# Audio tower, mix stage: the score banks' two head pairs in opposite phase

**Profiler page.** How to read it: one execution, slowest core, us unless ns; L and a number is a source line. 1 busy time by engine, 2 the same in 40 slices (tenths; PEclk the granted TensorE clock), 3 DMA queues, 4 the chain that set the end, 5 groups by cost and what they waited for, 6 DMA issues and landing times. The chain is left out here.

```text
span 2265.0 us, 48322 instructions
## 1 busy us (share of the span) xinstructions
PE 2022.6 (89%) x18131; PEld 1350.4 (60%) x18131; DVE 1243.2 (55%) x2010; ACT 1075.5 (47%) x2528; POOL 614.2 (27%) x1292
## 2 busy tenths in 40 slices
PE   3999999999999879998849999996699999899985
PEld 2777777777777658886625555553244454545443
DVE  4666666656665445553442333334356777676675
ACT  1565556555566433332224444443245555555544
POOL 1334434344433200001902333332000112121223
PEclk8999999999999979998658999998699999999995
DMA  2000000000000010000000000000000000000000
GB/s 77 20 10 11 12 17 9 10 10 19 10 0 1 1 35 1 0 0 1 1 0 1 2 0 0 0 1 1 1 2 1 2 4 5 3 7 2 5 4 14
DMA packets 16936, 16.98 MB, mean 7 GB/s; under 512 B 11550, under 2 KB 13406, under 8 KB 16798
## 3 DMA queue, kind: packets, MB, share of 16 engines
q1 hardware_dynamic: 16798, 15.19, 2.3%
HBM read 13.09 MB, written 2.10 MB: 7 GB/s over the span
## 5 line engine op out<-in xcount | busy, mean ns | idle before, releaser
L461 PE MATMUL pc<-cv_h,cv_ws 128*128 128x512 f32 x2112 | 558.0, 410 | 10.3 <-POOL cv_h L337 10.2
L461 PEld LDWEIGHTS pc<-cv_h,cv_ws 128*128 128x128 f32 x2112 | 387.6, 192 | 110.0 <-POOL cv_h L334 9.6
L638 DVE SCALAR_TENSOR_TENSOR cv_h<-pa,cv_h 128x512 fp32r<-128x512 f32 x256 | 164.7, 684 | 39.9 <-ACT cv_h L526 39.9
L1885 DVE TENSOR_REDUCE mx_mx<-mx_pS 128x8 f32<-128x1024 f32 x128 | 150.8, 1220 | 63.3 <-PE mx_pS L1610 61.3
L805 PE MATMUL ml_p<-ml_z1s,ml_w2s 128*128 128x512 f32 x768 | 180.3, 394 | 0.0
L805 PEld LDWEIGHTS ml_p<-ml_z1s,ml_w2s 128*128 128x128 f32 x768 | 144.3, 189 | 30.0
L526 ACT ACTIVATE cv_h<-pa 128x512 fp32r<-128x512 f32 x256 | 138.0, 589 | 49.2 <-PE pa L415 32.4
L540 ACT ACTIVATE tok<-pt 128x128 f32<-128x128 f32 x448 | 118.0, 280 | 80.6 <-PE pt L427 80.6
L320 POOL CAST cv_h<-cv_h 128x508 fp32r<-128x508 f32 x64 | 38.9, 607 | 415.5 <-DVE cv_h L638 415.5
L1740 ACT ACTIVATE mx_exT<-mx_pS 128x1024 f32<-128x1024 f32 x128 | 124.0, 1021 | 48.3 <-PE mx_pS L1625 48.1
L533 ACT ACTIVATE tok<-pc,cv_bc 128x512 f32<-128x512 f32 x112 | 77.2, 689 | 118.3 <-PE pc L461 118.3
(11 more groups left out here) (273 smaller groups left out, 4029.2 us busy)
## 6 DMA issues: line engine op xcount, KB each, us to landing
cv_xw<-x SPq DMA_DIRECT2D x16, 512.0 KB, 3.5
out<-tok SPq DMA_DIRECT2D x16, 128.0 KB, 2.0
weights<-mlp_w SPq DMA_DIRECT2D x1, 1024.0 KB, 7.5
feat<-w SPq DMA_DIRECT2D x1, 512.0 KB, 5.8
feat<-w SPq DMA_DIRECT2D x2, 256.0 KB, 6.4
weights<-masks SPq DMA_DIRECT2D x1, 512.0 KB
weights<-ffq SPq DMA_DIRECT2D x1, 320.0 KB
weights<-mlp_w SPq DMA_DIRECT2D x1, 256.0 KB, 5.0
```

The source lines that it names most:

```text
L461: m = pe.matmul(pc[:, b, :], ws[:, a, first_tap[kind] + k, :], src[k][:, c], start=(at == 0), stop=(at == total - 1))
L638: dve.scalar_tensor_tensor(phases0(buf, LO, q), windows0(q), 0.0, phases0(buf, HI, q).bitcast(F32), ALU.max, ALU.subtract).then_inc(s_a0fr ...
L1885: dve.tensor_reduce(mx[:, :, :].rearrange("p e (n c) -> p n e c", c=HP)[:, ns, :, DH], pS[:, ns, :].rearrange("p n (e t) -> p n e t", e=NE ...
```

**Old kernel.**

| | us |
|---|---|
| time, median of 3 runs | 2263.34 (2257.06 to 2266.88) |
| profiled execution, its own time | 2267.53 |
| span of its profile | 2265.0 |
| TensorE matmuls busy | 2022.6 (89%) |
| VectorE busy | 1243.2 (55%) |
| ScalarE busy | 1075.5 (47%) |
| busy from 1800 to 1900 us, inside the mix stage: TensorE, VectorE, ScalarE | 94.03, 70.65, 56.24 |

**Computes.**

```python
q = jnp.einsum('bnsd,neod->bneso', sx, wq)
k = jnp.einsum('bnsd,nod->bnso', sx, wk)
v = jnp.einsum('bnsd,nod->bnso', sx, wv)
causal = jnp.where(jnp.tril(jnp.ones((s, s), bool)), 0.0, -jnp.inf).astype(x.dtype)
scores = jnp.einsum('bnesd,bntd->bnest', q, k) * d ** 0.5 + causal
att = jax.nn.softmax(scores, axis=-1)
qkv = jnp.einsum('bnest,bntd->bnesd', att, v)
qkv = jnp.where(pad[:, :, None], 0.0, qkv)
out = jnp.transpose(qkv, (0, 1, 3, 2, 4)).reshape(b, nh, s, ne * d)
gs = jax.nn.softmax(jnp.einsum('bnsf,nef->bnse', out, gate_w) + gate_b[None, :, None, :], axis=-1)
mixed = jnp.einsum('bnsed,bnse->bnsd', out.reshape(b, nh, s, ne, d), gs)
...
```

**Patch.** The four banks are treated as two pairs. The opening slot of step j computes the first scores of item j for heads 0 and 1 and, in turn with them, the transposed scores of item j-2 for heads 2 and 3. The closing slot, after the gating product, computes the transposed scores of item j-1 for heads 0 and 1 and the first scores of item j for heads 2 and 3. The transposed scores go expert by expert, 128 columns each, where one matmul took 512 columns. VectorE takes one maximum after each slot, and ScalarE one exponential after each. `qA` gets two buffers and `exT` two for heads 0 and 1. On TensorE the product with v moves behind the closing slot and slot "b", and the transposes of the maxima behind slot "d". On VectorE `qA` of the step before comes first; four groups of small operations stay between the maxima, with two more (`second`, `gate_share`), and the masked output `om` moves behind the second maximum. The order of the k and q pieces changes.

```diff
-    KX, KSX, KK, KQ, KV = 0, 1, 2, 3, 7
+    KX, KSX, KQ, KK, KV = 0, 1, 2, 6, 7
...
-        qA = tmp("qA", [P, NE, P])
-        exT = tmp("exT", [P, NH, BANK])
+        qA = [tmp(f"qA{i}", [P, NE, P]) for i in range(2)]
+        exT = [tmp("exT_first", [P, 2, 2, BANK]), tmp("exT_last", [P, 2, BANK])]
...
-        PIECES = {(0, "a"): KX, (0, "b"): KSX, (0, "d"): KK, (1, "a"): KQ, (1, "d"): KQ + 1, (2, "a"): KQ + 2, (2, "d"): KQ + 3, (3, "d"): KV}
+        PIECES = {(0, "a"): KX, (0, "b"): KSX, (0, "d"): KQ, (1, "a"): KQ + 1, (1, "d"): KQ + 2, (2, "a"): KQ + 3, (2, "d"): KK, (3, "d"): KV}
...
                     ge(pe, s_tev, tokens_before(it, r, slot))
                     token(*at)
-            def scores(it, r):
-                j, g, b4, gp = it * 8 + r, it * 2 + r // GB, r % GB, r // GB
+            def first_scores(it, r, heads, e):
+                gp, b4 = r // GB, r % GB
                 cols = slice(b4 * P, b4 * P + P)
-                for n in range(NH):
-                    if n % 2 == 0:
-                        ge(pe, s_exp, 2 * j - 3 + n // 2)
-                    mask(causal, n)
-                if b4 == 0:
+                for n in heads:
+                    rows = slice(n * HP, (n + 1) * HP)
+                    m = pe.matmul(pS[:, n, e * P:(e + 1) * P], qT[gp][rows, e, cols], kT[gp][rows, cols],
+                                  start=False, stop=(e == NE - 1))
+                return m
+            def second_scores(it, r, lag, heads, e):
+                g, gp, b4 = earlier(it, r, lag)
+                cols = slice(b4 * P, b4 * P + P)
+                for n in heads:
+                    rows = slice(n * HP, (n + 1) * HP)
+                    m = pe.matmul(pS[:, n, e * P:(e + 1) * P], kT[gp][rows, cols], qA[(r - lag) % 2][rows, e, :],
+                                  start=False, stop=(e == NE - 1))
+                return m
+            FIRST, LAST = (0, 1), (2, 3)
+            def opening(it, r, has):
+                j, g = it * 8 + r, it * 2 + r // GB
+                if has(0):
+                    if has(2):
+                        pe.wait_ge(s_exp, 2 * j - 3)
+                    elif has(1):
+                        pe.wait_ge(s_max, 2 * j - 1)
+                    for n in FIRST:
+                        mask(causal, n)
+                if has(2):
+                    pe.wait_ge(s_max, bound(2 * j, 2 * B))
+                    if not has(0):
+                        pe.wait_ge(s_exp, 2 * j - 4)
+                    for n in LAST:
+                        mask(causalT, n)
+                if has(0) and r % GB == 0:
                     pe.wait_ge(s_qev, g * QP + KV)
                 for e in range(NE):
-                    for n in range(NH):
-                        rows = slice(n * HP, (n + 1) * HP)
-                        m = pe.matmul(pS[:, n, e * P:(e + 1) * P], qT[gp][rows, e, cols], kT[gp][rows, cols],
-                                      start=False, stop=(e == NE - 1))
-                m.then_inc(s_s, 1)
-
-            def scores_T(it, r):
-                g, gp, b4 = earlier(it, r, 1)
+                    if has(0):
+                        m = first_scores(it, r, FIRST, e)
+                    if has(2):
+                        m = second_scores(it, r, 2, LAST, e)
+                if has(0) or has(2):
+                    m.then_inc(s_s, 1)
+            def closing(it, r, has):
                 j = it * 8 + r
-                cols = slice(b4 * P, b4 * P + P)
-                for n in range(NH):
-                    if n % 2 == 0:
-                        pe.wait_ge(s_max, bound(2 * j + n // 2 + 1, 2 * B))
-                    mask(causalT, n)
-                pe.wait_ge(s_qa, j)
-                for n in range(NH):
-                    rows = slice(n * HP, (n + 1) * HP)
-                    m = pe.matmul(pS[:, n, :], kT[gp][rows, cols], qA[rows, :, :].rearrange("p e s -> p (e s)"), start=False, stop=True)
-                m.then_inc(s_sT, 1)
+                if has(1):
+                    pe.wait_ge(s_max, bound(2 * j + 1, 2 * B))
+                    if not has(0):
+                        pe.wait_ge(s_exp, 2 * j - 3)
+                    for n in FIRST:
+                        mask(causalT, n)
+                if has(0):
+                    if has(2):
+                        pe.wait_ge(s_exp, 2 * j - 2)
+                    elif has(1):
+                        pe.wait_ge(s_max, 2 * j)
+                    for n in LAST:
+                        mask(causal, n)
+                if has(1):
+                    pe.wait_ge(s_qa, j)
+                for e in range(NE):
+                    if has(1):
+                        m = second_scores(it, r, 1, FIRST, e)
+                    if has(0):
+                        m = first_scores(it, r, LAST, e)
+                if has(0) or has(1):
+                    m.then_inc(s_s, 1)
             def body(it, r, has):
                 j, g, gp = it * 8 + r, it * 2 + r // GB, r // GB
-                if has(0):
-                    scores(it, r)
+                opening(it, r, has)
                 through_pM(it, r, has, "a")
-                if has(2):
-                    g2, gp2, b2 = earlier(it, r, 2)
-                    if b2 == 0:
-                        pe.wait_ge(s_qev, g2 * QP + QP)
-                    pe.wait_ge(s_exp, 2 * j - 2)
-                    ge(pe, s_om, j - 2)
-                    for n in range(NH):
-                        m = pe.matmul(pO[n * HP:(n + 1) * HP, :], v1[gp2][:, b2, n * HP:(n + 1) * HP], exT[:, n, :], start=True, stop=True)
-                    m.then_inc(s_pv, 1)
                 at = group_at(it, r, has, 24)
                 if at:
                     pe.wait_ge(s_tev, count_of(at[0], X4))
...
                     for e in range(NE):
                         m = pe.matmul(pG[:, e * WG:(e + 1) * WG], om[:, e, :], selg[:, e, :], start=True, stop=True)
                     m.then_inc(s_gl, 1)
+                closing(it, r, has)
                 through_pM(it, r, has, "b")
-                if has(1):
-                    scores_T(it, r)
+                if has(2):
+                    g2, gp2, b2 = earlier(it, r, 2)
+                    if b2 == 0:
+                        pe.wait_ge(s_qev, g2 * QP + QP)
+                    pe.wait_ge(s_exp, 2 * j - 2)
+                    ge(pe, s_om, j - 2)
+                    for n in range(NH):
+                        e = exT[0][:, r % 2, n, :] if n in FIRST else exT[1][:, n - 2, :]
+                        m = pe.matmul(pO[n * HP:(n + 1) * HP, :], v1[gp2][:, b2, n * HP:(n + 1) * HP], e, start=True, stop=True)
+                    m.then_inc(s_pv, 1)
+                through_pM(it, r, has, "d")
                 if has(0):
                     pe.wait_ge(s_max, 2 * j + 2)
                     for e in range(NE):
                         m = pe.transpose(pT[:, e, :], mx[:, e, :], ident[:, :])
                     m.then_inc(s_t, 1)
-                through_pM(it, r, has, "d")
             steps(pe, B, LAG, 8, body)
         @block.scalar
...
                 if at:
                     act.wait_ge(s_c, at[0] * LINKS + 12)
                     act.activation(sqs[:, :, :], fg[:, :, :], ACT.Square).then_inc(s_sqs, 1)
+                if has(2):
+                    act.wait_ge(s_s, 2 * j + 1)
+                    ge(act, s_pv, j - 2)
+                    act.activation(exT[1][:, :, :], pS[:, 2:4, :], ACT.Exp, scale=SCALE).then_inc(s_exp, 1)
                 through_pM(it, r, has, "a")
                 if has(3):
                     g3, gp3, b3 = earlier(it, r, 3)
...
                 if at:
                     act.wait_ge(s_tg, at[0] + 1)
                     act.activation(gr[:, :, :].rearrange("p b n -> p (b n)"), pG[:, GATE:GATE + GB * NH], ACT.Copy).then_inc(s_gr, 1)
+                if has(1):
+                    act.wait_ge(s_s, 2 * j + 2)
+                    act.activation(exT[0][:, (r - 1) % 2, :, :], pS[:, 0:2, :], ACT.Exp, scale=SCALE).then_inc(s_exp, 1)
                 through_pM(it, r, has, "b")
-                if has(1):
-                    act.wait_ge(s_sT, j)
-                    for p in range(2):
-                        ns = slice(2 * p, 2 * p + 2)
-                        act.activation(exT[:, ns, :], pS[:, ns, :], ACT.Exp, scale=SCALE).then_inc(s_exp, 1)
                 through_pM(it, r, has, "d")
                 at = group_at(it, r, has, 10)
                 if at:
...
             def body(it, r, has):
                 j, gp = it * 8 + r, r // GB
-                cols = slice(r % GB * P, r % GB * P + P)
                 def on(lag, work):
                     at = group_at(it, r, has, lag)
                     if at:
                         work(*at)
+                def highest(slot):
+                    dve.wait_ge(s_s, 2 * j + slot + 1)
+                    ns = slice(2 * slot, 2 * slot + 2)
+                    dve.tensor_reduce(mx[:, :, :].rearrange("p e (n c) -> p n e c", c=HP)[:, ns, :, DH],
```

(32 more changed lines are left out.)

**Predicted.** The prediction took the mix stage to be bound by TensorE. Removing the exponentials' wait and the split mask gains 50 us over 64 items, less 22 us coming back, so 28 us: 2235 us, range 2218 to 2252.

**After the run.** New time over old: 0.9944, so faster.

The changed kernel takes 2251.46 us, the median of 9 runs (2248.98 to 2259.82), against 2265.2 us of 9 runs of the kernel before. The ratio is 0.9944, with a 95% interval from 0.9933 to 0.9955. It is 13.7 us faster, where 28 us were forecast. The profiled execution took 2252.42 us.

The account below looks back on a forecast made before the run.

Parts of the forecast that it names:

- the wait for the exponentials: Head of a mix-stage step: TensorE waits until ScalarE has read the banks for the next scores; 26.3 us in 69 waits.
- the split mask: Mix stage: the same wait splits the causal mask into two halves, costing another 21.1 us of TensorE over 60 steps.
- what comes back: One step in four: first maximum delayed behind VectorE's long tail, 16 us; 6 us more for shorter waits and stage ends.
- the matmul columns stay the same: Mix-stage slots on TensorE: columns unchanged because each slot still uses four row bands at once; no cost given.
- waits and ends together: Mix stage: allowance of 6 us for shorter waits like the late maximum's and for the ends of the stage.
- The strongest counter-case: Every mix-stage step: first maximum 1.2 us late, 77 us against 50 gained, 2290 us; slower by over 0.5% had chance 0.06.

**Why the prediction was half right.**

**Right: the wait for the exponentials and the split mask were the cost of a step, and the change removes most of it.** The forecast took 0.79 us a step for both, 3.2 us in four steps, and gave a part back. In the traces four steps away from the loop's turns fall from 36.9 to 34.8 us, 0.52 us a step, which is 33 us over 64 steps. TensorE's wait for the exponentials fell from 26.3 us to 5.6 us over the stage, and in four steps from 1.8 to 0.4 us. The masks kept TensorE busy for 5.00 us in four steps and now for 3.86 (the first number behind the length of the stretch; first the kernel before, then the changed one):

```profile
1905.69:1942.70 37.01, 5.00 (x128) 1.58 (x128) 1.00 0.02 4
```

```profile
2051.79:2086.56 34.77, 3.86 (x128) 1.24 (x128) 1.00 0.02 6
```

Together 2.6 us of the 3.2 us are gone.

**Near in size, wrong in kind: what comes back.** The forecast gave back 1 us in every fourth step, for a first maximum that comes late: a path of 5.1 us on VectorE against about 4 us of work on TensorE, and for the 4 us it named no row. That wait did not come. Between 1712 and 2155 us TensorE waited for a maximum once, for 0.65 us. Four steps still gain 2.1 to 2.3 us and not 3.2, so about 1 us is missing, as forecast; but that is luck. It is made up of 0.6 us of the old wait and of the masks that stayed and of two short new waits for ScalarE (0.15 us each). The wait that stayed stands once in four steps, where the exponential of heads 2 and 3 is late because ScalarE must load its tables for the square root and back. The chain that ended last in the changed kernel shows it:

```profile
2025.03 1.28 ACT L1788
...
2026.54 0.29 ACT mx_hstd L1792
2026.85 0.78 ACT L1767
...
2028.14 1.03 ACT mx_exT_last L1767
2029.17 0.14 issue
2029.31 0.41 PE mx_pS L1534 x8
```

The square roots' tables (1.28 us) come first, then those of the exponential, then the exponential itself, and only then the second half of the masks, which is split in this one step.

**Wrong: "the matmul columns stay the same", so nothing else was counted.** This is the step that failed. The columns do stay the same, but the number of instructions does not. From one turn of TensorE's loop to the next, a pass of the kernel before has 836 matmuls and 836 weight loads, and a pass of the changed kernel 1028 of each (busy us and count of PE, then of PEld; first the kernel before, then the changed one):

```profile
1974.20:2048.90 74.70, 71.09 (x836) 38.41 (x836) 51.20 (x90) 39.36 (x64) 14.96 (x17) 0.98 0.02 5
```

```profile
1964.20:2036.80 72.60, 67.78 (x1028) 43.22 (x1028) 53.57 (x95) 40.91 (x66) 16.17 (x19) 1.00 0.03 6
```

The shorter pass could run from code still in place: between 1896 and 1969 us no 16 KB transfer of code came in. The kernel before loaded code in every other pass only. The longer pass loads its code every time, and at each of the three turns TensorE stands still, 2.54, 2.41 and 2.78 us, 7.7 us in all, where the kernel before had one such stop of 3.4 us. A transfer of code begins within 0.4 us of the start of each of the three stops; that TensorE waits for just this code is inferred from it. The Trainium skill (Runtime: NRT & Kernel Launch, section Instruction fetch mechanics) gives TensorE room for 2048 instructions, filled in blocks of 16 KiB, and says that a taken branch whose target lies outside the current window of two pages must wait for a fetch. The traces agree with the size as far as they go: with waits and register instructions a pass counts 1823 before and 2209 after. They do not agree with the window of two pages for the shorter pass: the branch back over its 1823 instructions took two of its three turns without a stop, and a whole pass without a transfer.

**The main cause of the missing half, shown:** these stops and the clock behind them. With TensorE's steps written out, and no other edit, the changed kernel took 2231.43 us in place of 2251.46. The three stops vanished and with them the 14 us stretch at the lower clock, which alone had cost about 7 us (14 us at 1.2 GHz are 7 us of work at 2.4). In the traces, one of each form, this is 13.7 us between the first transposes of the maxima and the last (546.6 to 532.9 us). Of the rest of the 20 us, 4.3 us stand behind the last transposes, and their cause is open. The kernel before written out took 2264.57 us, no measurable change. So the same change, freed of the loop, is worth 33 us and not 14.

That the length of the code brings the loading and the stops, and not the new order of waits, was shown apart. The kernel before with nothing but the transposed scores cut into products of 128 columns also loaded code in a pass that had needed none, and had gaps of 2.15, 2.39 and 1.84 us at its three turns. It became slower, 2273.35 us (ratio 1.0026, 1.0010 to 1.0042), but only 1.9 us of this stand at the turns.

**A smaller loss, seen but not isolated: the start of the stage.** The stage's first product starts at 1596 us in the kernel before, earlier than the 1640 us named at its profile. From there to the first transposes of the maxima it takes 34.1 us in place of 28.6, in the changed kernel with the loop and with the steps written out. The clock stays low longer (to 1635 us where it rose at 1623 us before, with a start of the stage 2 us later), and in the first slots only two of the four row bands have work. The transposes also come one product later in the step. How much of the 5.5 us is the clock stays open; no run separated it. The forecast had allowed 6 us for waits and ends together.

**The strongest counter-case, a maximum that is late in every step, did not come true:** TensorE waited 3.2 us for it at the masks in the whole stretch, where that case took 77 us.

**What to carry to other kernels.**

Count instructions, not only columns, when a product in a loop is cut into smaller ones: look at the code transfers of one loop pass before and after, and at what the engine waits for at the turn. A pass that runs without transfers is an asset that a change can lose, and the loss shows as "issue" at the loop's first instruction and as a lower clock behind it. Once the code is loaded in every pass anyway, writing the steps out is the first thing to try; here it brought 20 us on one kernel, 13.7 of them in the stretch with the turns, and nothing on its predecessor, which loaded code in every other pass.

**What the runs showed of the hardware.**

The kernel before ran loop passes alternately: the pass from 1896 to 1969 us had no 16 KB transfer of code, the next had one about every 10 us, and the one after that none again between 2042 and 2116 us. Straight code loads just as often (about one transfer in 8 us in the written-out form) without a single stop. So here it was the turn that cost time, not the loading.

A stop of under 3 us was followed at once by 3.4 us at the lower clock in one case (1891 us), by 13.7 us in another (2038 us) and by none in the third (1964 us), in the same trace. That trace also has 3.4 us at the lower clock twice without such a stop ahead of it (1779 and 2175 us).
